# Full attention with a residual and a LayerNorm: a loop over pairs of sequences becomes a schedule of one-sequence slots

**Profile.** The page is one execution under the profiler, slowest core; times in us unless marked ns, Lnnn a source line. Parts: engine busy times, 40 slices in busy tenths (PEclk is TensorE's granted clock), DMA queues, the critical chain, the costliest instruction groups (busy, mean ns, idle before and its releaser), DMA issues. The chain is left out here.

```text
span 2064.7 us, 39551 instructions
## 1 busy us (share of the span) xinstructions
PE 1797.4 (87%) x14940; PEld 1598.2 (77%) x14940; DVE 1196.1 (58%) x2534; ACT 986.5 (48%) x1957; POOL 399.4 (19%) x651
## 2 busy tenths in 40 slices
PE   2799999967999999478859778959999999999998
PEld 1577777746787887355549778959999999999998
DVE  2566676634676676388848768833444444444443
ACT  2267776642555555555547546523333333333331
POOL 3533443001011110144427600000000000000000
PEclk9699999977999999799969989979999999999999
DMA  6865665517877773450000042130000000000000
GB/s 164 173 128 128 134 142 128 99 40 164 182 156 164 162 161 81 149 165 0 0 1 2 14 146 83 61 116 6 10 20 10 10 10 10 20 10 10 10 16 11
DMA packets 107275, 159.95 MB, mean 77 GB/s; under 512 B 13424, under 2 KB 85872, under 8 KB 103152
## 3 DMA queue, kind: packets, MB, share of 16 engines
q1 hardware_dynamic: 102032, 154.14, 30.7%
q10 hardware_dynamic: 5120, 4.20, 1.1%
HBM read 107.97 MB, written 49.81 MB: 76 GB/s over the span
## 5 line engine op out<-in xcount | busy, mean ns | idle before, releaser
L2110 ACT ACTIVATE ffn_slots<-ps,ffn_sh 128x256 f32<-128x256 f32 x256 | 107.3, 470 | 322.5 <-PE ps L2016 322.2
L2016 PE MATMUL ps<-ffn_uT_hi,h 128*128 128x256 f32 x1024 | 245.1, 282 | 2.5 <-DVE ffn_uT_lo L2170 2.5
L2016 PE MATMUL ps<-ffn_uT_lo,h 128*128 128x256 f32 x1024 | 244.8, 282 | 0.0
L2016 PE MATMUL ps<-ffn_gT_lo,ffn_h 128*128 128x256 f32 x1024 | 243.8, 281 | 0.0
L2016 PE MATMUL ps<-ffn_gT_hi,ffn_h 128*128 128x256 f32 x1024 | 243.7, 281 | 0.0
L2016 PEld LDWEIGHTS ps<-ffn_uT_hi,h 128*128 128x128 f32 x1024 | 193.7, 189 | 2.7 <-DVE ffn_uT_lo L2170 2.7
L2016 PEld LDWEIGHTS ps<-ffn_uT_lo,h 128*128 128x128 f32 x1024 | 193.7, 189 | 0.0
L2016 PEld LDWEIGHTS ps<-ffn_gT_hi,ffn_h 128*128 128x128 f32 x1024 | 192.8, 188 | 0.0
L2016 PEld LDWEIGHTS ps<-ffn_gT_lo,ffn_h 128*128 128x128 f32 x1024 | 192.7, 188 | 0.0
L218 POOL TENSOR_TENSOR shifted<-moments,eps 128x2 f32<-128x2 f32 (+1 forms) x24 | 9.7, 404 | 847.4 <-DVE moments L189 847.4
L679 ACT ACTIVATE cross_probs<-ps 128x512 f32<-128x512 f32 x192 | 115.2, 602 | 110.3 <-PE ps L489 72.2
(11 more groups left out here) (425 smaller groups left out, 5316.9 us busy)
## 6 DMA issues: line engine op xcount, KB each, us to landing
latent_split<-latent_qk_hi SPq DMA_DIRECT2D x16, 512.0 KB, 3.0
latent_split<-latent_qk_lo SPq DMA_DIRECT2D x16, 512.0 KB, 4.1
queries<-latent_split SPq DMA_DIRECT2D x32, 256.0 KB, 4.7
keys<-latent_split SPq DMA_DIRECT2D x32, 256.0 KB, 6.4
cross_split<-cross_qk_hi SPq DMA_DIRECT2D x16, 512.0 KB, 3.2
cross_split<-cross_qk_lo SPq DMA_DIRECT2D x16, 512.0 KB, 4.4
queries<-cross_split SPq DMA_DIRECT2D x32, 256.0 KB, 4.9
keys<-cross_split SPq DMA_DIRECT2D x32, 256.0 KB, 6.8
```

The lines of the kernel that those rows point to most:

```text
L2016: last = nc.tensor.matmul(out_ap, a, b, start=start and n == 0, stop=stop and n == 1, **kw)
L2110: last = nc.scalar.activation(slots[:, p % 2, a], halved(HIDDEN_BANK + p % 2)[:, a, :], ACT.Gelu, scale=scales[:, 2 * p + a:2 * p + a + 1])
```

**Old kernel.**

- runs, median of 3: 2072.0 us (2063.0 to 2072.25)
- the profiled execution: 2066.47 us, span 2064.7 us
- granted TensorE clock, mean: 0.943 of 2.4 GHz
- TensorE busy: 1797.4 us (87%)
- VectorE busy: 1196.1 us (58%)
- ScalarE busy: 986.5 us (48%)
- GpSimd busy: 399.4 us (19%)

**Computes.**

```
q = x @ W_q.T + b_q
k = ctx @ W_k.T + b_k
v = ctx @ W_v.T + b_v
scores = einsum('bqd,bkd->bqk', q, k) * 256 ** -0.5
attn = softmax(scores, axis=-1)
x = layernorm(x + einsum('bqk,bkd->bqd', attn, v))
```

**Patch.** The loop over pairs is replaced by straight-line code over slots s = -3 to 17. In slot s TensorE does scores of sequence s+1, output of s, keys and queries of s+2, transposes of the probabilities of s+1, transposes of the state of s+3, values of s+2. Each product has a PSUM bank of its own, seven in all, one sequence deep, so each step also waits until the former sequence's bank has been read; tiles in SBUF are two deep. The state is transposed straight from core.X, and the copies to x_now are gone. The value bias is no longer added to v: since the rows of a softmax sum to one, GpSimd adds it to the residual in core.X, after the state's transposes. GpSimd also splits the context into high and low parts, and makes the whole set of row statistics, and ScalarE normalizes (`normalize`) instead of VectorE. `split_weights` loads each weight as one DMA of 256 KB, and the same block also issues the first two contexts and the three biases. The arithmetic is otherwise the same. The core of the diff:

```diff
-def split_weights(nc, core, name, jobs, lo_used=None):
+def split_weights(nc, core, name, jobs, others):
...
+        raw = [mem.enter_context(nc.sbuf_tensor(f"{name}_raw{n}", hi.shape, F32)) for n, (_, hi, _) in enumerate(jobs)]
+        loaded = [core.semaphore(f"{name}_loaded{n}") for n in range(len(jobs))]
+        hi_done = core.semaphore(f"{name}_hi_done")
...
+                for n, (src, _, _) in enumerate(jobs):
+                    sp.dma_start(raw[n][:], src).then_inc(loaded[n], 16)
+                for dst, src, done in others:
+                    sp.dma_start(dst, src).then_inc(done, 16)
...
+                for n, (_, hi, _) in enumerate(jobs):
+                    act.wait_ge(loaded[n], 16)
+                    nc.scalar.copy(hi[:], raw[n][:]).then_inc(hi_done, 1)
...
+                for n, (_, hi, lo) in enumerate(jobs):
+                    dve.wait_ge(hi_done, n + 1)
+                    nc.vector.tensor_sub(lo[:], raw[n][:], f32(hi[:]))
...
+        split_weights(nc, core, "full_w", [(w["W_q"], *w_q), (w["W_k"], *w_k), (w["W_v"], *w_v)],
+                      [(c_in[n][:], ctx_dram[n], ctx_in[n]) for n in range(2)] + [(b_q[:], w["b_q"], biases_in), (b_k[:], w["b_k"], biases_in), (b_v[:, 0, :], w["b_v"].partition_broadcast(P), biases_in)])
...
+        XT_BANK, K_BANK, Q_BANK, V_BANK, S_BANK, P_BANK, O_BANK = range(7)
+        SLOTS = range(-3, B + 2)
...
-                for j in range(1, STEPS):
-                    sp.wait_ge(xT_raw, CHAINS * j)
-                    sp.wait_ge(cT_ready, CHAINS * j)
-                    load_pair(j)
+                for i in range(2, B):
+                    sp.wait_ge(cT_ready, i - 1)
+                    sp.dma_start(c_in[i % 2][:], ctx_dram[i]).then_inc(ctx_in[i % 2], 16)
+                    if i - 2 < len(core.early):
+                        sp.dma_start(f32(core.early[i - 2][0]), core.early[i - 2][1]).then_inc(core.early_in, 16)
...
-                    pe.wait_ge(x_copied, 16 * CHAINS * j + 16 * CHAINS)
+                def turn_state(i):
+                    if i >= 1:
+                        pe.wait_ge(xT_ready, i)
+                    for c in range(DT):
                         for t in range(TT):
+                            last = nc.tensor.transpose(halved(XT_BANK)[:, c, t * P:(t + 1) * P], core.X[:, i, t * D + c * P:t * D + (c + 1) * P], core.ident[:])
+                    last.then_inc(xT_raw, 1)
...
+                def scores(i):
+                    pe.wait_ge(k_ready, i + 1)
+                    pe.wait_ge(q_ready, i + 1)
+                    if i >= 1:
+                        pe.wait_ge(exped, i)
...
+                def turn_probs(i):
+                    pe.wait_ge(exped, i + 1)
+                    if i >= 1:
+                        pe.wait_ge(pT_ready, i)
...
+                def outputs(i):
+                    pe.wait_ge(pT_ready, i + 1)
+                    pe.wait_ge(v_ready, i + 1)
+                    if i >= 1:
+                        pe.wait_ge(rows_added, i)
...
+                for s in SLOTS:
+                    if live(s + 1):
+                        scores(s + 1)
+                    if live(s):
+                        outputs(s)
+                    if live(s + 2):
+                        keys(s + 2)
+                        queries(s + 2)
+                    if live(s + 1):
+                        turn_probs(s + 1)
+                    if live(s + 3):
+                        turn_state(s + 3)
+                    if live(s + 2):
+                        values(s + 2)
...
+                def exponentials(i):
+                    act.wait_ge(bias_ready, i + 1)
+                    if i >= 2:
+                        act.wait_ge(pT_raw, i - 1)
+                        act.wait_ge(rows_added, i - 1)
+                    for t in range(TT):
+                        last = nc.scalar.activation(probs[i % 2][:, t, :], halved(S_BANK)[:, t, :], ACT.Exp, bias=bias[i % 2][:, t:t + 1], scale=scale, accum_out=sums[i % 2][:, t:t + 1])
+                    last.then_inc(exped, 1)
...
+                def normalize(i):
+                    act.wait_ge(rstd_ready, i + 1)
+                    for t in range(TT):
+                        n = TT * (i % 2) + t
+                        last = nc.scalar.activation(tile_of(core, i, t), core.rows[:, n, :], ACT.Identity, scale=core.rstd[:, n:n + 1], bias=core.offset[:, n:n + 1])
+                    last.then_inc(normalized, 1)
...
+                for s in SLOTS:
+                    if live(s + 1):
+                        exponentials(s + 1)
+                    if live(s + 2):
+                        projected_hi(s + 2, k_raw, K_BANK, k, b_k, k_hi)
+                        projected_hi(s + 2, q_raw, Q_BANK, q, b_q, q_hi)
+                    if live(s + 1):
+                        probs_hi(s + 1)
+                    if live(s + 3):
+                        state_hi(s + 3)
+                    if live(s + 2):
+                        values_hi(s + 2)
+                    if live(s - 1):
+                        normalize(s - 1)
...
+                def split_context(i):
+                    pool.wait_ge(ctx_in[i % 2], 16 * (i // 2) + 16)
+                    if i >= 2:
+                        pool.wait_ge(v_raw, i - 1)
+                    nc.gpsimd.tensor_copy(cT[i % 2][0][:], c_in[i % 2][:])
                     pool.drain()
+                    nc.gpsimd.tensor_tensor(cT[i % 2][1][:], c_in[i % 2][:], f32(cT[i % 2][0][:]), ALU.subtract).then_inc(cT_ready, 1)
+
+                def add_bias(i):
+                    pool.wait_ge(xT_raw, i + 1)
+                    rows = core.X[:, i, :].rearrange("p (t d) -> p t d", d=D)
+                    nc.gpsimd.tensor_tensor(rows, rows, b_v[:].to_broadcast([P, TT, D]), ALU.add).then_inc(x_biased, 1)
...
+                for s in SLOTS:
+                    if live(s + 3):
+                        split_context(s + 3)
+                    if live(s + 2):
+                        add_bias(s + 2)
+                    if live(s):
+                        row_statistics(s)
...
-                def add_value_bias(e, j):
-                    dve.wait_ge(v_raw, nth(j, e))
-                    nc.vector.tensor_add(v_f[e][:], bank(e, VB), b_v[:].to_broadcast([P, TT, D])).then_inc(v_biased, 1)
...
+                def split_values(i):
+                    dve.wait_ge(v_hi, i + 1)
+                    nc.vector.tensor_sub(v[i % 2][1][:], halved(V_BANK), f32(v[i % 2][0][:])).then_inc(v_ready, 1)
...
+                def add_rows(i):
+                    dve.drain()
+                    dve.wait_ge(out_raw, i + 1)
+                    dve.wait_ge(x_biased, i + 1)
+                    if i >= 2:
+                        dve.wait_ge(normalized, i - 1)
+                    for t in range(TT):
+                        last = nc.vector.scalar_tensor_tensor(core.rows[:, TT * (i % 2) + t, :], halved(O_BANK)[:, t, :], inv_sum[i % 2][:, t:t + 1], tile_of(core, i, t), ALU.mult, ALU.add)
+                    last.then_inc(rows_added, 1)
...
+                for s in SLOTS:
+                    if live(s + 1):
+                        maxima(s + 1)
+                    if live(s):
+                        add_rows(s)
+                    if live(s + 2):
+                        split_projected(s + 2, k_hi, K_BANK, k, b_k, k_ready)
+                        split_projected(s + 2, q_hi, Q_BANK, q, b_q, q_ready)
+                    if live(s + 1):
+                        split_probs(s + 1)
+                    if live(s + 3):
+                        split_state(s + 3)
+                    if live(s + 2):
+                        split_values(s + 2)
```

More of the change, by code:

```diff
@@ L1694, in full_attention @@
     scale = D ** -0.5
+    ALL = slice(None)
     with ExitStack() as mem:
@@ new lines, in keys, with queries, values @@
+                def keys(i):
+                    pe.wait_ge(cT_ready, i + 1)
+                    if i >= 1:
+                        pe.wait_ge(k_ready, i)
+                    project(K_BANK, cT[i % 2], w_k, k_raw)
+                def queries(i):
+                    pe.wait_ge(xT_ready, i + 1)
+                    if i >= 1:
+                        pe.wait_ge(q_ready, i)
+                    project(Q_BANK, xT[i % 2], w_q, q_raw)
+                def values(i):
+                    if i >= 1:
+                        pe.wait_ge(v_ready, i)
+                    for t in range(TT):
+                        for c in range(DT):
+                            last = product(nc, halved(V_BANK)[:, t, :], halves(cT[i % 2], ALL, c, slice(t * P, (t + 1) * P)), halves(w_v, ALL, c), c == 0, c == DT - 1)
+                    last.then_inc(v_raw, 1)
@@ new lines, in scores @@
+                def scores(i):
+                    pe.wait_ge(k_ready, i + 1)
+                    pe.wait_ge(q_ready, i + 1)
+                    if i >= 1:
+                        pe.wait_ge(exped, i)
+                    for t in range(TT):
+                        for c in range(DT):
```

(10 more changed lines are left out.)

278 lines of the change are left out of this document (76 added, 202 removed).

**Outcome.** Run time went down by 1.2%.

| | before | changed |
|---|---|---|
| median of 4 runs | 2071.93 us (2063.0 to 2072.25) | 2042.26 us (2039.44 to 2050.26) |
| the profiled execution | 2066.47 us, span 2064.7 | 2050.26 us, span 2047.7 |
| granted TensorE clock, mean | 0.943 | 0.948 |

The ratio is 0.988, with a 95% interval of 0.9856 to 0.9905: 1.2% faster. The forecast was 2045 us, range 2034 to 2058. The changed kernel was timed once more beside the experiments: ratio 0.9876 (0.9858 to 0.9895).

What follows compares the result with a forecast made beforehand. TensorE was nearest to full, held up by the bare chain behind the probabilities' transposes. Start 6.9, ramp 17.0, slots 110.5, tail 12.3 and clock 1.4 gave 148.1 us for 172.6, so 2042.0, forecast as 2045 us, range 2034 to 2058.

Steps and rivals of the forecast that it cites:

- Start to the first transposes: From the stage's first DMA to TensorE's first transpose, which no longer waits for state copies: 6.9 us.
- Ramp: From the first transposes to the start of slot 0, with keys and queries at the low clock: 17.0 us.
- Fourteen slots: Full slots 0 to 13, each TensorE's own work of 7.89 us if nothing is late: 110.5 us.
- Tail and a spell of low clock: From slot 14 to the last state tile 12.3 us, plus 1.4 us for a low-clock spell.
- The room of q's chain: q's low part is ready at 7.59 us of a slot, wanted by the next scores at 7.89: 0.3 us.
- the walk: One slot laid out on TensorE from its scores at t = 0 to the end of values at 7.89 us.
- what GpSimd does to VectorE: Every large VectorE step has a PSUM input or is a statistic, which speaks against GpSimd stretching it.
- The rival that VectorE comes late: VectorE or q's chain late, TensorE waits at each slot's scores: 4 to 14 us back; chance 0.21.
- VectorE's slot: VectorE's work in a slot of 7.89 us: 5.85 us, with drains some 6.8.
- the rule of the Trainium skill: Bias and context back on VectorE would take its slot from 6.8 to about 8.2 us, costing 4 us.
- GpSimd "at no price": GpSimd's some 5.3 us of work in a 7.89 us slot is wanted a slot later, so priced at nothing.
- The clock: Clock 1.00 in the slots; the rival had short halts lowering it to 1.2 GHz, 6.6 us a slot; chance 0.03.

Runs made afterwards that it cites:

- e1_bare_chain: Changed kernel with each output product put right behind the transposes of its own probabilities, as before the change; slot 9.67 us, ratio 1.0039 to the kernel before.
- e4: Changed kernel with the negated row maxima in a free PSUM bank instead of an SBUF tile; slot 7.89 us, ratio 0.9908 to the kernel before.
- e3: Changed kernel with the context's cast back on ScalarE, its low part and the value bias on VectorE; slot 7.83 us, ratio 0.9882 to the kernel before.
- e10: Changed kernel with the context's low part worked out three times on GpSimd; slot 7.83 us, stage 149.2 us, a single run of 2050.52 us.
- e11: Kernel with early output product, but the next sequence's values between the transposes and that product; slot 8.83 us, ratio 0.9983 to the kernel before.

**Why the prediction was right, point by point.**

**What bounds the kernel, and that the gain is in the slots.** Right: 23.9 of 27.7 us lie in the fourteen slots, and e1_bare_chain gives back the whole gain and 2.8 us more. Terms, forecast and measured in the profiled execution:

- Start to the first transposes: 6.9, measured 6.45.
- Ramp, from the first transposes to the second scores: 17.0, measured 15.9 (1197.00 to 1212.91). The clock rose while the first queries ran, not behind them (keys and queries 4.4 us in place of 5.1), and the first exponentials took 2.95 in place of 3.5.
- Fourteen slots: 110.5, measured 109.6 (1212.91 to 1322.53). 7.83 a slot, not 7.89; the sum of TensorE's own work held to 1%.
- Tail and a spell of low clock: 12.3 + 1.4, measured 12.9. The spell came, from 1329.1 on, in the last output product.
- Sum 148.1, measured 144.9 us, so -27.7 where -24.5 was forecast. The medians differ by 29.7. All four terms were a little high, none by over 1.1 us. That the median lies only 2.7 us from the forecast is in part luck: the forecast for the profiled execution was 2042.0 us and it took 2050.26, by time spent outside the stage, and the 3 us that were added for the scatter of the runs had no trace behind them.

**The room of q's chain**, 0.3 us by the walk: 0.29 from the end of q's low part to the scores, of which the hop of 0.09 has to go, so 0.20 us; the walk had left that hop out. The walk has the exponentials ready at 3.7 us, and the hold makes them 1.07 us later; the size stayed right because the hold only ate the gap of 0.48 us that VectorE had ahead of q's low part.

**The step that failed: what GpSimd does to VectorE.** The prediction said that every large VectorE step has PSUM as an input or is a statistic, and looked only at large ones. A step of 128x2 elements was the one held, by 1.07 us in most slots. It cost no time here, because VectorE had room: with the hold gone (e4) the slot is no shorter. The earlier trace rows had the warning: an SBUF-only step stretched from 0.42 to 1.52 us. The rival that VectorE comes late had its chance rightly, with the wrong victim in mind.

**VectorE's slot**, 5.85 us of work and 6.8 with drains. Its work was about that or a little more: busy 7.17 us a slot (104.79 / 114.5 x 7.83) less a hold of 1.05 (the 13 steps from 1215 to 1315 take 1.22 on average) is 6.12, and e4, without a hold, has 80.34 / 100 x 7.89 = 6.34. The 0.95 for drains was too high: in e3 VectorE is busy for 7.28 us of a slot of 7.83, so at most 0.55 was lost, and TensorE waits for none of it. Therefore the estimate that the rule of the Trainium skill (GPSIMD Engine Reference, section 4.1: elementwise work belongs on VectorE) would cost 4 us fell: with the rule followed, in e3, the slot is the same and the stage 1.3 us shorter. GpSimd "at no price" was right in the slots (e10), but at the start its 1.28 us subtraction is on the path.

**The clock.** Rightly 1.00 through the slots, so the rival was rightly small. But the prediction laid 0.77 us a pair of the kernel before to low clock after a halt, and the halt alone doesn't explain it: of the six halts of about 1.8 us in its loop from 1211 to 1325.5 three were followed by a spell of some 3 us, which began 0.7 to 1.3 us after TensorE had started again, and three were not. Two microseconds after TensorE started again, with a spell and, in the next pair, without one:

```profile
1234.00:1235.00 1.00, 1.00 (x7) 1.00 (x7) 0.88 (x2) 0.00 (x0) 0.00 (x0) 0.50 1.00 385
...
1254.00:1255.00 1.00, 1.00 (x11) 1.00 (x10) 0.84 (x2) 0.00 (x0) 0.00 (x0) 1.00 0.95 363
```

With a halt of 1.56 us in each slot e1 shows none. So some 0.4 us a sequence of what was gained belongs to the clock (an estimate, half of 0.77), and what brought the spells on before stays open.

**What to carry to other kernels.**

Take the chain from a TensorE result through ScalarE and VectorE back to TensorE, and put as much TensorE work of other items behind its first step as the chain is long, but see that each in-order queue on the way still reaches the step that feeds the next chain first. When work goes to GpSimd, list VectorE's SBUF-to-SBUF steps of any size, and ask who waits for each. Measure a change of one stage by that stage's length and by its matmuls per microsecond; run times and busy shares are coarser.

**What the hardware showed that was not expected.**

- A VectorE tensor_scalar of 128x2, from SBUF to SBUF, takes 0.17 us alone and up to 1.24 us when a 128x512 addition of GpSimd began before it; with its input in PSUM it took 0.16 in 16 of 16 (e4).
- It depends on phase: with 2.6 us more of GpSimd work in a slot it took 0.17 us in the median and 0.30 on average (e10).
- TensorE kept clock 1.00 over 140 us in which it stood for 1.56 us in every 9.67 (e1), and 0.51 in every 8.83 (e11). In the kernel before, halts of 1.8 us were followed by low clock in three of six cases.
- The scores, products and transposes took 7.83 us a slot in five kernels, and 7.89 in e4, where the matmuls of the values start 0.004 us further apart, with no wait in the trace. Not explained.
